# Attention scores as 64-row array tiles, with keys widened fourfold instead of eightfold

### Which function is being tuned?

```python
n, d = (16, 16)                        # heads, head size; DIM = 256
q = rms_norm(x @ Wq + bq, gq).reshape(b, -1, n, d)
k_img = rms_norm(ctx_img @ Wk_img + bk_img, gk_img).reshape(b, -1, n, d)
v_img = (ctx_img @ Wv_img + bv_img).reshape(b, -1, n, d)
scores = jnp.einsum('bqnd,bknd->bnqk', q, k) * d ** -0.5
probs = jax.nn.softmax(scores, axis=-1)
img_x = jnp.einsum('bnqk,bknd->bqnd', probs, v)
out = img_x.reshape(b, -1, n * d) @ Wo + bo
```

### What was edited?

Each score matmul takes 64 of the 128 rows of a chunk, the four heads whose columns it makes, instead of all 128 rows. The first matmul of a chunk reads partitions 0 to 63 of the queries and keys, the second partitions 64 to 127. They write the same two PSUM banks as before. The two halves share one set of 512 widened columns, so `widen` writes four copies of the keys per chunk instead of eight, and the mask has four columns, which repeat every 64 rows. The number of matmuls, their moving columns (512) and their output (128 x 512) stay.

```diff
-    ("heads", H // 2), ("neg_half", 2 * T),
+    ("heads", H // 4), ("neg_half", 2 * T),
@@ attention_phase
-    kw = w[:, 0:2048].rearrange("p (c h n) -> p c h n", c=DC, h=HH)
+    kw = w[:, 0:DC * HG * P].rearrange("p (c h n) -> p c h n", c=DC, h=HG)
@@ score
                 for g in range(2):
-                    mm = pe.matmul(m.ps[c * 2 + g], qt[:, u, c],
-                                   kw[:, c, g * HG:(g + 1) * HG].rearrange("p h n -> p (h n)"), start=True, stop=True)
+                    half = slice(64 * g, 64 * (g + 1))
+                    mm = pe.matmul(m.ps[c * 2 + g], qt[half, u, c],
+                                   kw[half, c].rearrange("p h n -> p (h n)"), start=True, stop=True)
                 mm.then_inc(scored, 1)
@@ gpsimd
-            heads = m.c("heads").unsqueeze(2).to_broadcast([P, HH, S])
+            heads = m.c("heads").unsqueeze(2).to_broadcast([P, HG, S])
@@ widen
-                    pool.tensor_tensor(kw[:, c], kt[:, u, c].unsqueeze(1).to_broadcast([P, HH, S]), heads,
+                    pool.tensor_tensor(kw[:, c], kt[:, u, c].unsqueeze(1).to_broadcast([P, HG, S]), heads,
                                        ALU.mult).then_inc(k_wide, 1)
@@ constants
-    c["heads"] = i[:, None] // HD == np.arange(H // 2)[None, :]
+    c["heads"] = (i[:, None] // HD) % 4 == np.arange(H // 4)[None, :]
```

### What does the profiler show before the change?

How to read it: one execution, slowest core, us unless ns; L and a number is a source line. 1 busy time by engine, 2 the same in 40 slices (tenths; PEclk the granted TensorE clock), 3 DMA queues, 4 the chain that set the end, 5 groups by cost and what they waited for, 6 DMA issues and landing times. The chain is left out here.

```text
span 951.8 us, 13899 instructions
## 1 busy us (share of the span) xinstructions
PE 802.0 (84%) x3856; PEld 518.1 (54%) x3857; DVE 534.9 (56%) x1198; ACT 318.0 (33%) x632; POOL 329.1 (35%) x306
## 2 busy tenths in 40 slices
PE   7797738999999996985999998546999999999920
PEld 5575534666666663453566665335566666666610
DVE  4526861222222220884778776685677777777628
ACT  3124322222222221121565565234322222222217
POOL 0256300111111110056445441102466666666420
PEclk9798977999999998997999999768999999999975
DMA  7710274000000001106300000491122222222239
GB/s 255 300 53 1 69 228 151 22 22 22 22 26 24 26 19 42 58 0 223 131 1 0 0 0 1 125 401 32 55 89 88 87 87 85 88 88 86 68 123 352
DMA packets 46077, 84.53 MB, mean 89 GB/s; under 512 B 5664, under 2 KB 31136, under 8 KB 45792
## 3 DMA queue, kind: packets, MB, share of 16 engines
q1 hardware_dynamic: 36544, 58.21, 17.2%
q0 software_dynamic: 9504, 25.96, 8.5%
HBM read 64.89 MB, written 19.27 MB: 88 GB/s over the span
## 5 line engine op out<-in xcount | busy, mean ns | idle before, releaser
L1854 PE MATMUL psum<-weights,stage 128*128 x320 | 146.1, 600 | 2.0 <-ACT stage L1907 1.7
L1048 POOL DMA_INDIRECT stage<-xn,source x99 | 97.9, 988 | 136.1 <-SPq L1787 56.8
L1120 PE MATMUL psum<-weights,stage 128*128 x304 | 139.7, 604 | 1.0 <-ACT stage L1183 1.0
L1219 DVE TENSOR_TENSOR rows<-psum,rows 128x512 f32<-128x512 f32 x38 | 26.3, 692 | 170.9 <-ACT rows L1174 170.9
L1054 POOL DMA_INDIRECT y<-bias,dest x80 | 79.7, 997 | 64.7 <-DVE bias L1820 52.5
L1799 DVE TENSOR_TENSOR stage<-psum,rows 128x512 f32<-128x512 f32 x80 | 51.6, 686 | 74.8 <-PE psum L1854 74.8
L1854 PEld LDWEIGHTS psum<-weights,stage 128*128 128x128 f32 x320 | 58.4, 193 | 61.4 <-issue 61.4
L1120 PEld LDWEIGHTS psum<-weights,stage 128*128 128x128 f32 x304 | 55.9, 194 | 58.4 <-issue 58.4
L1737 POOL TENSOR_TENSOR weights<-stage,const 128x1024 f32<-128x1024 f32 x32 | 60.2, 1901 | 57.5 <-ACT stage L1669 55.6
L1054 POOL DMA_INDIRECT y<-stage,dest x19 | 18.8, 991 | 173.5 <-ACT stage L1188 173.5
L1875 PE MATMUL psum<-weights,proj 128*128 x320 | 75.9, 380 | 2.1 <-ACT proj L1915 2.1
(11 more groups left out here) (225 smaller groups left out, 1392.3 us busy)
## 6 DMA issues: line engine op xcount, KB each, us to landing
weights<-in_L_ffn_gate_up_proj SPq DMA_DIRECT2D x16, 512.0 KB, 10.6
rows<-y SPq DMA_DIRECT2D x12, 512.0 KB, 8.7
weights<-in_L_ffn_Wg SPq DMA_DIRECT2D x4, 1024.0 KB, 11.0
weights<-in_L_ffn_Wu SPq DMA_DIRECT2D x4, 1024.0 KB, 13.0
xn<-stage SPq DMA_DIRECT2D x8, 512.0 KB, 3.2
weights<-in_L_ffn_Wd SPq DMA_DIRECT2D x4, 1024.0 KB, 9.7
weights<-in_L_ffn_down_proj SPq DMA_DIRECT2D x16, 256.0 KB, 5.6
rows<-_L_ffn_gate_up_proj_bias SPq DMA_DIRECT2D x1, 4096.0 KB, 16.0
```

What stands on the lines that cost most here:

```text
L1048: pool.indirect_dma_start(rows_in[:, i], None, a[f"xn{n}"], bass.IndirectOffsetOnAxis(ap=m.source[:, b:b + 1], axis=0)).then_inc(rows_in_s ...
L1120: mm = pe.matmul(ps[:, :], xt[:, c], rhs, start=(c == 0), stop=(c == DC - 1))
L1219: steps.did(dve.tensor_tensor(prod[:, u], g_ps[u][:, :], sig[:, u], ALU.mult))
L1854: mm = pe.matmul(gu[u][:, w], xt[:, u, w, c], rhs, start=(c == 0), stop=(c == DC - 1))
```

### How long did it take before?

| what | us |
|---|---|
| median of 3 runs | 955.14 |
| lowest and highest of them | 952.85, 955.19 |
| span of the profiled execution | 951.8 |
| TensorE matmul busy, whole span | 802.0 (84%) |
| VectorE busy, whole span | 534.9 (56%) |
| ScalarE busy | 318.0 (33%) |
| GpSimd busy | 329.1 (35%) |

### Did it help?

Change in run time: -1.5%.

The kernel takes 938.55 us (median of 4 runs, 936.3 to 941.94) where it took 954.4 us (4 runs, 952.85 to 955.19). The ratio on record is 0.9845, with a 95% interval of 0.9823 to 0.9867; the two medians alone give 0.983, which lies inside it. The profiled execution is the fastest of the four, with a span of 934.5 us against 951.8, so the two traces differ by 17.3 us where the medians differ by 15.9.

The account below looks back on a forecast made before the run. The prediction took TensorE to bound the attention layer: a tile period of some 7.8 us instead of 8.9 saves 10 to 17 us over 15 tiles, and the halved widening 1 to 3 us, giving 939 us, range 931 to 950.

Parts of the forecast that it names:

- The main cause: Attention layer's score matmuls: TensorE bounds the layer, so the gain must come from the two 64-row halves running side by side.
- whether the overlap is whole: Score matmuls: whole overlap takes 1.72 us of TensorE work off a tile; three slots of four remaining, 0.86 us.
- The inference from the value matmuls: Value matmuls on four 32-column tiles: 0.036 us per pass against 0.107 at the score rate, so this program's tiles overlap.
- the cost of entering and leaving the tiles: Attention tile on TensorE: about 0.1 us a switch into or out of tiled form, 0.2 to 0.4 us per tile.
- VectorE was said to set the new period: Attention loop: TensorE's period falls to 7.5 to 8.4 us, VectorE with waits takes 7.6, so the period becomes some 7.8.
- the start: Start of the attention layer: the halved widening saves 1 to 3 us there only, as GpSimd has slack later.
- The way to the other side: Score matmuls: halves don't overlap, 32 groups pay switches for 6.4 us, less 2 at the start: 959 us; slower 0.07.

### Why was the prediction right, and which of its steps missed?

The forecast was 939 us, in a range of 931 to 950; the kernel takes 938.55 us. The main cause is the one it named, but one step about the new limit was wrong, and two sizes were off.

**The main cause: the two 64-row halves run side by side on TensorE, which bounds the attention loop.** A float32 score matmul over 512 columns took two passes of 0.43 us each; the two matmuls of a chunk took 1.72 us and now take 1.06, with the passes starting in pairs at 506.37 us and about 506.90. A tile went from 8.92 to 7.90 us, and over the 13 tiles from the third to the last that is 13.27 of the 17.48 us by which the attention phase is shorter. With the 64-row matmuls alone, and the keys still widened eightfold, the kernel took 939.2 us. With both matmuls of a chunk put on the same 64 rows it took 969.6 us, slower than before: half the rows are no cheaper by themselves. The Trainium skill, TensorEngine Tiling (Array Packing), in its section Key Properties, says that different tiles can load weights and multiply in parallel; the trace agrees, with all four weight loads inside the first 0.4 us of a chunk and the passes starting in pairs.

**Right: whether the overlap is whole.** The forecast left open whether three of four slots would remain, because a matmul's two passes might have to end before the next matmul's start. They do not: two slots remain. The inference from the value matmuls, whose 16 passes on 32-column tiles took 0.57 us, carried over to row tiles.

**Mis-sized: the cost of entering and leaving the tiles.** The forecast took 0.1 us for each switch between the 128-row and the tiled form, from a gap ahead of the value matmuls, and so 0.2 to 0.4 us per tile. It is 0.68 us per tile, or 0.34 per chunk of scores, shown by the run with both matmuls of a chunk on the same rows: its tile takes 9.60 us against 8.92, with no overlap in either. About 0.2 us of the 0.34 lies at the entry. The eight transposes ahead of the scores take 1.03 us to the first score pass instead of 0.93, which is the gap that the forecast had read, and the first pass takes 0.53 us instead of 0.43, which it had not. About 0.15 us lies at the exit: the last pass takes 0.09 us longer until the next transposes, and the four transposes behind it take 0.49 us instead of 0.44. With the measured cost the sum closes: 8.92 - 4 x 0.43 + 0.68 = 7.88 us, measured 7.90. The same section of the Trainium skill says that changing the tiling mode drains TensorE; the trace is in line with it on both sides. The first weight load of the scores starts with their first pass (506.37 us) and that of the transposes behind them with the first transpose (507.43), where the 128-row form has them 0.11 and 0.43 us ahead.

**Wrong: VectorE was said to set the new period.** The forecast let TensorE fall to 7.5 to 8.4 us, put VectorE with its waits at 7.6, and set 7.8 for the two together. With a fifth of VectorE's work in the loop taken away (its row top found over 64 keys instead of 128) the period stayed at 7.9 us. VectorE does not set the period; TensorE does, busy in all of the 60 us from 500 to 560. That the 7.8 was near the 7.9 is luck: by the forecast's own terms whole overlap and a switch cost of 0.2 to 0.4 us give a TensorE period of 7.4 to 7.6 us, and the coupling with VectorE that isn't there made up for the switch cost that was too small. The closeness of the 939 us is partly luck too: a period of 7.8 instead of 8.9 us over 15 tiles is 16.5 us, which with 1 to 3 us for the start gives 936 to 938 us, and the 939 lies nearer the middle of the stated 10 to 17 us. Measured in the traces, the phase gave 3.47 us at its start, 13.27 in the loop and 0.74 at its end.

**Mis-sized: the start.** The forecast gave 1 to 3 us to the shorter first widening. That is worth 0.86 us: with the fourfold widening alone the phase is shorter by just that, and the kernel, at 952.9 us, can't be told from the kernel before. But the start up to the third tile's scores gave 3.5 us as a whole. Nearly half of that comes from the first chunk of scores, most of which runs at a granted clock of 0.50, where lying side by side gives back more: from its first score pass to the first row top it takes 2.13 us instead of 3.82. In the steady loop GpSimd has slack, as forecast: its widening, 27.4 us shorter in sum, moves the period by nothing.

**The way to the other side did not come.** It had the halves not overlap, at 959 us. The run that forces this takes 969.6 us, so the alternative was also priced too low: by the switch cost (0.68 instead of 0.4 us per tile, 3.6 us over 13 tiles), and by the start, where it had taken 2 us off and the run lost 6, with the granted clock at half until after 464 us instead of 450.

### What carries over to other kernels?

Where a contraction is masked down to a few rows and TensorE bounds the loop, split the rows so that neighbouring matmuls use different row halves: here each pair then cost one and a toll, and the widened operand shrank with it. The two matmuls wrote different PSUM banks, before and after; one bank for both was not tried. Count the toll for every group that stands between full-array work, here 0.34 us in and out at full clock: with two matmuls of 512 columns to a group it took 40% of the gross gain (0.68 of 1.70 us per tile). Longer groups should spread it over more work, which no run here tried. Shortening an off-path engine's work at the same time was worth only its first instance, before the pipeline was full (0.86 us).

### What did the runs show of the hardware that was not expected?

A short gap ahead of a tiled group shows only part of what the group costs. At full clock the gap ahead of the 64-row scores is 0.10 us, but the first pass behind it is 0.10 us longer too, and leaving adds 0.15, in all 0.34 us per group. It is the same whether the group's passes then run side by side or one after another (9.60 - 8.92 us with two groups per tile and no overlap; 7.90 us where full overlap without a toll would give 7.20).

The granted clock at the start of the phase also differs from trace to trace. It was back at 1.00 at about 450 us in the kernel before and in the change, fell to 0.50 again at 452 to 454 us in the run that widened eightfold with 64-row matmuls (1.5 us of phase time), and stayed at 0.50 until after 464 us in the run with both matmuls on the same rows (6 us). That last one is hardly the chance of one execution: all four runs of that kernel have a mean granted clock of 0.915 and lie between 968.8 and 971.41 us. For the other it isn't shown whether the edit or the single execution moved the clock, and what decides it is open. Two of the four runs of the changed kernel took 940.8 and 941.94 us against 936.3, with mean granted clocks of 0.918 and 0.915 against 0.923 and 0.925. Only one of the four was traced, so where that clock was lost isn't shown.
